# Silu's table loaded ahead of the first expert stage, and its row gathers issued four tiles ahead in place of three

## What was changed

Two edits in the first expert stage. `FIRST` goes from 3 to 4: four gathers stand ahead of the gate parts, and gather t waits for the copy of tile t - 4. And `act_all` begins with one activation of a single column with silu, from `zeros` into `gt`, whose result nothing reads; it stands ahead of all waits of the stage. The lines behind the second edit have numbers higher by one in the changed kernel.

```diff
@@ -56,7 +56,7 @@
     BLOCK = 8
     R = 4
     RW = 2 * R
-    XR, FIRST = 8, 3
+    XR, FIRST = 8, 4
     EPS = 1e-5
@@ -1051,6 +1051,7 @@
             def act_all(eng):
+                eng.activation(gt[:, 0, 0:1], zeros[:, 0:1], ACT.Silu)
                 eng.wait_ge(s("rows_b"), 16 * 2 * G)
                 for e in range(NE):
                     eng.wait_ge(w_in[e], 16)
```

## The program it belongs to

```
logits = x @ router_w + router_b              # x: layer-normalised, 2048 x 128; 8 experts
route  = softmax(logits);  max_ind = argmax(route);  max_prob = max(route)
for e in range(8):                            # w1: 128 x 1024, w2: 512 x 128
    a, g = split(x @ w1[e], 2)
    y = silu(a) * g @ w2[e]
    out = where(max_ind == e, y, out)
x = x + tanh(g_ffn[0]) * out * max_prob
```

## The kernel as it stood

| What | us |
|---|---|
| Median of three runs | 322.66 |
| The runs | 322.40, 322.66, 324.33 |
| The profiled execution, whole | 325.92 |
| Its span, from the first to the last instruction | 324.2 |
| Whole less span | 1.72 |
| Busy in the span: PE, DVE, ACT, POOL | 295.1, 194.5, 165.3, 134.0 |

### One profiled run, no edit

One profiled execution on the slowest core, in us unless ns is written; L12 is line 12 of the kernel. 1 busy time (PEld: TensorE's weight loads), 2 busy tenths in 40 slices (PEclk: granted clock), 3 DMA queues, 4 the chain that ended last, 5 costly groups with the idle time before them and its releaser, 6 DMA issues.

```text
span 324.2 us, 8562 instructions
## 1 busy us (share of the span) xinstructions
PE 295.1 (91%) x2893; PEld 241.3 (74%) x2905; DVE 194.5 (60%) x598; ACT 165.3 (51%) x344; POOL 134.0 (41%) x316
## 2 busy tenths in 40 slices
PE   8997988897999999988799999989689999999995
PEld 3646673797998999734577877776347999999995
DVE  7638969343434333276777887864686565556663
ACT  1254431644544553442776658688403655556561
POOL 7732412732364333245565556461114244452232
PEclk9999999999999999999999999999999999999999
DMA  7919987276121000418676564206982111111000
GB/s 201 374 59 330 388 254 226 74 157 152 34 67 42 24 26 26 131 48 206 142 155 176 148 152 123 53 6 208 311 265 74 42 41 51 52 51 33 18 19 24
DMA packets 35085, 40.22 MB, mean 124 GB/s; under 512 B 4592, under 2 KB 30227, under 8 KB 33955
## 3 DMA queue, kind: packets, MB, share of 16 engines
q1 hardware_dynamic: 29172, 31.81, 34.1%
q0 software_dynamic: 2560, 6.30, 6.5%
q10 hardware_dynamic: 3312, 1.58, 1.8%
HBM read 28.87 MB, written 10.50 MB: 121 GB/s over the span
## 4 chain that ended last, share of the span: by engine, by line
PE 71%; DVE 13%; issue 4%; ACT 4%; POOL 3%; DMA 3%; DVEq 0%; ACTq 0%; POOLq 0%
PE bank L1229 11%; PE pairA L1219 6%; PE pairA L993 6%; PE pairB L1219 5%; PE pairB L993 5%; PE pairB L334 5%; PE bank L1751 5%; PE bank L1001 5%; PE pairA L1721 3%; DMA qs<-rows_b_d,inv_i 3%; PE pairB L1737 3%; DVE maxi L1821 2%; PE bank L1769 1%; PE bank L1491 1%; POOL lnv L290 1%
## 5 line engine op out<-in xcount | busy, mean ns | idle before, releaser
L1821 DVE TENSOR_REDUCE maxi<-pairA 128x8 f32<-128x1024 f32 x30 | 36.7, 1222 | 11.7 <-PE pairA L1721 11.5
L1229 PE MATMUL bank<-wring,prob 128*128 (+1 forms) x312 | 41.9, 277 | 0.2
L1229 PEld LDWEIGHTS bank<-wring,prob 128*128 128x128 f32 x312 | 38.2, 192 | 1.4 <-issue 1.0
L1793 ACT ACTIVATE prob<-pairB 128x1024 f32<-128x1024 f32 x30 | 30.7, 1024 | 14.4 <-PE pairB L1737 14.4
L1370 POOL DMA_INDIRECT out_x<-qs,inv_i x16 | 15.7, 983 | 33.8 <-DVE qs L1324 33.8
L1127 POOL DMA_INDIRECT qs<-rows_b_d,inv_i x16 | 15.6, 974 | 33.9 <-DVE big L1076 19.6
L1051 ACT ACTIVATE xn<-wring 128x1024 f32 x22 | 23.1, 1052 | 8.5 <-issue 7.7
L1279 ACT ACTIVATE xn<-wring 128x516 f32 x37 | 23.5, 634 | 7.6 <-DVE job_i L774 7.3
L290 POOL TENSOR_TENSOR lnv<-lnv,neg_half 128x4 f32<-128x4 f32 (+1 forms) x12 | 14.8, 1231 | 29.4 <-DVE lnv L285 29.4
L1001 PE MATMUL bank<-wring,prob 128*128 x184 | 24.7, 277 | 1.4 <-DVE prob L1081 1.4
L1364 POOL DMA_INDIRECT qs<-rows_d_d,inv_i x16 | 15.5, 969 | 24.6 <-DVE big L1317 12.8
(11 more groups left out here) (311 smaller groups left out, 643.0 us busy)
## 6 DMA issues: line engine op xcount, KB each, us to landing
wring<-in_wts SPq DMA_DIRECT2D x8, 768.0 KB, 7.7
wring<-in_wts SPq DMA_DIRECT2D x8, 514.0 KB, 5.1
ks<-kparts_d SPq DMA_DIRECT2D x12, 192.0 KB
qs<-qparts_d SPq DMA_DIRECT2D x9, 192.0 KB
kparts_d<-parts SPq DMA_DIRECT2D x8, 192.0 KB
qparts_d<-parts SPq DMA_DIRECT2D x8, 192.0 KB, 2.6
ctx_s<-kparts_d SPq DMA_DIRECT2D x6, 192.0 KB
ctxT<-qparts_d SPq DMA_DIRECT2D x6, 192.0 KB
```

The lines of the kernel that those rows point to most:

```text
L1229: j = eng.matmul(bank[1 + i % 2][:, 0:D], act[:, i % 2, c_, :], down_weights(e, o), start=(c_ == 0), stop=(c_ == C1 - 1))
L1793: eng.activation(prob[:, at.half(5), :, :].rearrange("p h t -> p (h t)"), turned_in(at.unit(5))[:, :, :].rearrange("p a t -> p (a t)"), AC ...
L1821: eng.reduce_max(maxi[:, at.half(0), :], scores_in(at.unit(0))[:, :, :].rearrange("p a (h t) -> p (a h) t", t=T), AX).then_inc(s("mx"), 1)
```

## A guess before measuring

The chain of waits was nearly all TensorE, leaving it in the first expert stage for silu's table load and a row gather. Table 1.2 plus gathers 2.4 gave 322.66 - 3.6 = 319.1 us, range 318.2 to 321.7.

## On the chip

Change in run time: -0.88%.

The changed kernel took 319.92 us, median of 22 runs (318.60 to 324.72); the kernel before, beside it, 322.88 (22 runs). The ratio is 0.9912, interval 0.9886 to 0.9938: 2.84 us less (322.88 x 0.0088), between 2.0 and 3.7. The forecast was 319.1, with 318.2 to 321.7. The gain lies just under the 1% from which the prediction would have called the kernel faster, so by that bound it is "no change"; the interval does not contain 1, so some gain is there.

What follows compares the result with a forecast made beforehand.

Steps and rivals of the forecast that it cites:

- The table: ScalarE, first expert stage: silu's table loads in idle time, so the first down product starts earlier; 1.2 us gained.
- held gathers: Rival, first expert stage: key loads hold gathers whenever issued, tile 7 still at 81.47; gain 0.2, 322.4 us; chance 0.13.
- The fourth gather: GpSimd, first expert stage: earlier issues of tiles 6 to 8 remove most of TensorE's 2.84 us stall; 2.4 us gained.
- cover of the gate parts: GpSimd's gate parts end later, at 62.4, still ahead of TensorE's placing at 62.78; costs nothing, 0.4 us to spare.
- residual stall: TensorE at tile 8: one more gather among the key loads leaves some 0.5 us of stall; 0.45 taken off 2.84.
- The sum: Whole kernel: table 1.2 plus fourth gather 2.4 make 3.6 us, from 2.0 to 4.05.
- I carry the terms over one to one: Whole kernel: terms from the profiled execution taken off the 322.66 us median in full, 3.6 us, giving 319.1.
- the shift passes through to the end: From tile 8 through SP's load of x to the next stage: the 3.6 us gain reaches the kernel's end.
- Gathers in their turn: Rival, first expert stage: gathers always come in turn, so the whole 2.84 us stall goes; 318.6 us; chance 0.10.
- Late gate parts: Rival, GpSimd: gate parts end at some 64.0, holding TensorE and SP's loads; up to 323.9 us, slower; chance 0.05.

Runs made afterwards that it cites:

- before_again: The kernel before, profiled and timed once more with no edit: 323.46 us, ratio 0.9986 to the kernel before.
- gathers_only: The kernel before with gathers four ahead, silu's table loaded where it was: 320.52 us, ratio 0.9910 to the kernel before.
- table_only: The kernel before with silu's table loaded early, gathers still three ahead: 322.77 us, ratio 0.9973 to the kernel before.

## Review

### Why the prediction was right, point by point

**The table.** The step was right: the load lies in the 7.74 us of idle time, silu follows the weight copy, and TensorE is next in line. Forecast 1.2, measured 1.05 (15.67 to 14.62): the down product came at 63.34, as worked out, but of what products without a gap were to add (up to 1.25 in all) little came. What the prediction did not see is that the term stands only together with the other one. Alone it is waited for at tile 6, by the mechanism of the rival of the held gathers: issued 1.06 us earlier after tile 0 than in before_again, among loads that began as long after it (6.7), the gather let tile 6 go only 0.41 earlier (19.53 and 19.94 after tile 0). With four ahead it shows at tile 8 (24.62 to 23.60 and 23.14), though the median cannot tell gathers_only (0.9910) from the whole change (0.9919).

**The fourth gather.** Issue times, cover of the gate parts (0.41 us), flights (8.3 to 10.8 us for tiles 6 to 8 where the traces with four ahead have them, 9.5 and 10.1 taken) and the residual stall were right: 0.0, 0.6 and 0.16 us at tile 8, for which 0.45 had been taken. That the key loads, with the small loads behind them, make the flights long is shown by holding them back. The runs without a profiler have the stall too, which the prediction had left open: holding the loads back took 3.1 us (1.8 to 4.3) off the median. What was mis-sized is the stall that was there to win: 2.84 was the one profiled execution's, in which the key loads also began 0.73 us late, and 2.03 the second's. The term of 2.4 is 8.37 to 8.99 against 10.40 to 11.21; between the means of the traces, 8.63 and 10.80, it is 2.2.

**The sum.** 3.6 was forecast, 1.05 + 2.2 = 3.2 comes from the traces, and 2.84 (2.0 to 3.7) from the times. Of the 0.4 between forecast and traces 0.15 is the table's and 0.2 the stall's; the step from 3.2 to 2.84 lies within the interval, which contains 3.6 as well. The side of its own bound that the prediction held likelier (0.55), more than 1% less, was missed by 0.12%. "I carry the terms over one to one" is the step to mend: the execution lay 3.26 us above the median, and 1.75 of that stood behind tile 8, in a stretch that the change does not shorten (43.74 and 43.73). That the shift passes through to the end held.

**The rivals.** Held gathers: not in the changed kernel, since tile 7 came at 77.81 and not at 81.5, but it is near to the trace of the table alone (tile 8 at 84.20, 84.26 by the rival). Gathers in their turn: the first trace looks like it (no wait at all), the second does not. The Trainium skill, page "DMA: Bandwidth & Descriptors", section "Queues, rings and completion order", has each DMA engine switch between its queues after every packet. The trace disagrees, if the profile counts the same packets: while tile 6's gather was in the air all through 70 to 74 us, 130 packets of the loads passed and 23 of the gathers. Late gate parts: not with four ahead; with six they end at 65.08, past the 62.78 named, and TensorE waits 2.04 us.

### What to carry to other kernels

A wait that is removed ahead of a stall pays little or nothing until the stall is gone: look for the next row that waits for something with its own timetable, and add two edits up only with that in view. Prefetching further ahead is one way round a bulk load, keeping the bulk load out of the way for 38 us is another, worth as much here (0.9910 and 0.9905); and what stands behind the prefetch in its engine's list sets how far ahead it may go. A stall read from one execution is a sample: if that execution lies 1% above the median, read a second one before sizing a term.

### What was not expected of the hardware

A 128 KB gather lands in 2.8 us by itself and takes 8 to 11 beside nine loads, while the gathers' queue moves 0.06 MB in 4 us. A gather that is issued earlier behind the start of the loads need not land as much earlier: 1.06 us earlier in table_only than in before_again, and tile 6 was taken 0.41 earlier. Issued earlier still, 0.78 us behind their start in the changed kernel in place of 2.60, it was there in time. And executions of one kernel differ in whole pieces: the stage began at 57.61 to 59.77, and the first trace of the kernel before has two late stretches behind tile 8, 1.75 us in all, whose cause stays open; the granted clock was 1.00 there (92 to 103 us) as in before_again.
